# The third chunk of x loaded a second time and transposed by one product instead of two

**Trace summary.** How to read it: one execution, slowest core, us unless ns; L and a number is a source line. 1 busy time by engine, 2 the same in 40 slices (tenths; PEclk the granted TensorE clock), 3 DMA queues, 4 the chain that set the end, 5 groups by cost and what they waited for, 6 DMA issues and landing times.

```text
span 315.6 us, 8849 instructions
## 1 busy us (share of the span) xinstructions
PE 304.4 (96%) x2306; PEld 295.2 (94%) x2306; DVE 271.4 (86%) x1867; ACT 273.6 (87%) x1160; POOL 212.4 (67%) x373
## 2 busy tenths in 40 slices
PE   7999889999999999999999999999999999998976
PEld 7897789888999999999999999999999999998965
DVE  7938747988899998999899989998989899998894
ACT  3636679999999999999999999999999999999941
POOL 3164347488878797878878897879777977675210
PEclk9999979999999999999999999999999999999998
DMA  7991000000120212021202011010202120010101
GB/s 213 350 295 25 3 1 13 2 0 3 34 62 25 62 33 65 24 63 33 64 24 61 29 39 56 23 58 20 62 24 64 33 64 23 24 32 23 40 23 64
DMA packets 15129, 17.01 MB, mean 54 GB/s; under 512 B 2592, under 2 KB 14536, under 8 KB 15080
## 3 DMA queue, kind: packets, MB, share of 16 engines
q1 hardware_dynamic: 15040, 16.38, 17.4%
q10 hardware_dynamic: 40, 0.07, 0.1%
HBM read 10.55 MB, written 5.24 MB: 50 GB/s over the span
## 4 chain that ended last, share of the span: by engine, by line
PE 86%; DVE 5%; ACT 4%; DMA 2%; POOL 1%; issue 1%; SPq 0%; POOLq 0%; DVEq 0%
PE gv_ps L1092 24%; PE mi_ps L1127 13%; PE mi_ps L1051 12%; PE sc_ps L1071 11%; PE et_ps L1079 10%; PE mi_ps L1105 3%; ACT e_sb L627 2%; PE mi_ps L1029 2%; PE gv_ps L1209 2%; DMA place_ctx<-in_ctx 2%; DVE place_ctxT L796 1%; PE gv_ps L1176 1%; PE sc_ps L1188 1%; PE mi_ps L1234 1%; PE mi_ps L1031 1%; PE et_ps L1209 1%
## 5 line engine op out<-in xcount | busy, mean ns | idle before, releaser
L627 ACT ACTIVATE e_sb<-sc_ps,negmax 128x60 f32<-128x60 f32 x640 | 153.2, 355 | 6.3 <-DVE negmax L788 5.0
L796 DVE CUSTOM_DVE_ANT_0 place_ctxT<-gv_ps,e_sb 128x60 f32<-128x60 f32 x640 | 100.8, 213 | 18.6 <-PE gv_ps L1092 17.0
L1092 PE MATMUL gv_ps<-tab,place_w 128*128 128x160 f32 x640 | 113.7, 300 | 0.0
L1092 PEld LDWEIGHTS gv_ps<-tab,place_w 128*128 128x128 f32 x640 | 94.5, 190 | 1.6 <-ACT place_w L645 0.7
L1071 PE MATMUL sc_ps<-km,qs 128*128 128x256 f32 x320 | 77.1, 323 | 0.0
L645 ACT COPY place_w<-et_ps 128x256 f32<-128x256 f32 x160 | 68.9, 431 | 0.3
L1079 PE MATMUL et_ps<-ident,e_sb 128*128 128x128 f32 x320 | 61.9, 275 | 3.9 <-ACT e_sb L627 3.6
L788 DVE TENSOR_REDUCE negmax<-sc_ps 128x4 f32<-128x240 f32 x160 | 63.4, 396 | 0.0
L796 DVE DVE_READ_ACCUMULATOR2_ANT quad<- 128x1 f32 x640 | 52.4, 82 | 0.0
L636 ACT COPY fin<-gv_ps 128x80 f32<-128x80 f32 x160 | 44.1, 276 | 7.2 <-DVE quad L796 5.9
L1071 PEld LDWEIGHTS sc_ps<-km,qs 128*128 128x128 f32 x320 | 48.5, 192 | 0.2 <-issue 0.2
(11 more groups left out here) (180 smaller groups left out, 564.1 us busy)
## 6 DMA issues: line engine op xcount, KB each, us to landing
x_nat<-in_x SPq DMA_DIRECT2D x16, 320.0 KB, 3.2
out<-place_w SPq DMA_DIRECT2D x32, 160.0 KB, 1.8
place_ctx<-in_ctx SPq DMA_DIRECT2D x4, 256.0 KB, 4.1
place_w<-in_L_xattn_W_v SPq DMA_DIRECT2D x1, 640.0 KB, 6.6
place_w<-in_L_xattn_W_k SPq DMA_DIRECT2D x1, 640.0 KB, 7.9
place_w<-in_L_xattn_W_k_ip SPq DMA_DIRECT2D x1, 640.0 KB, 8.5
place_w<-in_L_xattn_W_v_ip SPq DMA_DIRECT2D x1, 640.0 KB, 9.7
place_ctxT<-in_L_xattn_W_out SPq DMA_DIRECT2D x1, 640.0 KB
```

The lines of the kernel that those rows point to most:

```text
L627: last = nc.scalar.activation(e_sb[:, slot, TOK * j:TOK * j + T], sc_ps[:, bank, TOK * j:TOK * j + T], ACT.Exp, bias=negmax[:, slot, j:j + 1])
L796: last = v.tensor_tensor_reduce(out=junk[:, u % 2, j, 0:T], in0=gv_ps[:, u % 2, TABW * j:TABW * j + T], in1=e_sb[:, u % ERING, TOK * j:TOK ...
L1092: last = mm(gv_ps[:, u % 2, 2 * TABW * r:2 * TABW * r + 2 * TABW], eT[:, u % TRING, P * r:P * r + P], tab[:, b % 2, h:h + 2, :].rearrange( ...
```

**Old kernel.**

| what | value |
|---|---|
| timed runs | 315.75 us median (313.99, 315.75, 316.29) |
| profiled execution, its own time | 317.4 us |
| its span in the profile | 315.6 us |
| busy over the span: TensorE, ScalarE, VectorE, GpSimd | 304.4, 273.6, 271.4, 212.4 us |
| busy from 100 to 160 us (60 us): TensorE, ScalarE, VectorE | 60.00, 57.86, 54.87 us |
| granted TensorE clock, mean | 0.989 |
| mean DMA rate over the span | 54 GB/s |
| transfer of x, 320 KB, issue to landing | 3.2 us |
| chain that ended last: TensorE, VectorE, ScalarE | 86%, 5%, 4% of the span |

**Reference program.**

```python
B, S, C = 8, 512, 320          # x; context: 64 tokens of 512, the last 4 are "ip" tokens; 20 heads of 16
q = heads(x @ W_q)
k_t, v_t = heads(text @ W_k), heads(text @ W_v)
probs_t = softmax(q @ k_t.T * 16 ** -0.5)
text_out = probs_t @ v_t
k_ip, v_ip = heads(ip @ W_k_ip), heads(ip @ W_v_ip)
qsem = l2norm(probs_t @ text)
fused = q @ k_ip.T * 16 ** -0.5 + 0.5 * (qsem @ l2norm(ip).T)
probs_ip = softmax(fused) * mask
out = (text_out + probs_ip @ v_ip) @ W_out + b_out + x
```

**Modification.** A tile `x_third` of two slots is added. For each half it takes columns 256 to 319 of the half's two tiles side by side, so that its 128 columns are the third chunk of tile 0 and then of tile 1. One transpose of it then gives tile 0 in PSUM partitions 0 to 63 and tile 1 in partitions 64 to 127, 128 columns each, where before two transposes wrote 256 columns into partitions 64 to 127. `x_hi` and `x_low` read it as two instructions of 128 columns each. The 16 additional transfers of 64 KB are issued by SyncE next to the transfers of x; a slot of `x_third` is filled again when the transpose that read it is done.

```diff
--- before.py
+++ after.py
@@ -116,6 +116,7 @@
         wo_parts = sb("wo_parts", [P, 2, 2, C], F32R)
         mask_sb = sb("mask_sb", [P, TILES])
         x_nat = sb("x_nat", [P, XRING, 2, C])
+        x_third = sb("x_third", [P, 2, P])
 
         ident = sb("ident", [P, P])
         head_of_row = sb("head_of_row", [P, HPC])
@@ -188,6 +189,7 @@
         in_wkip, in_wvip, in_wo, in_ip = sem("in_wkip"), sem("in_wvip"), sem("in_wo"), sem("in_ip")
         in_mask = sem("in_mask")
         in_x = [sem(f"in_x{n}") for n in range(XRING)]
+        in_x3 = [sem(f"in_x3_{n}") for n in range(2)]
         y_stored = [sem(f"y_stored{n}") for n in range(YRING)]
         consts_step, ident_made, consts_made, zeros_made = (
             sem("consts_step"), sem("ident_made"), sem("consts_made"), sem("zeros_made"))
@@ -335,7 +337,15 @@
         def _(sp):
             for q in range(PAIRS):
                 sp.dma_start(ctx_nat[:, q, :], ctx_tokens.rearrange("(q b) t e -> q (b t) e", b=2)[q]).then_inc(in_ctx[q], DMA)
+            def load_third(half):
+
+                if half >= 2:
+                    sp.wait_ge(xT_done, 2 * half - 2)
+                sp.dma_start(x_third[:, half % 2].rearrange("p (t c) -> p t c", t=2),
+                             x_half(half)[:, :, 2 * P:C]).then_inc(in_x3[half % 2], DMA)
+
             sp.dma_start(x_nat[:, 0], x_half(0)).then_inc(in_x[0], DMA)
+            load_third(0)
             sp.dma_start(wv, w_v.rearrange("(c p) n -> p c n", p=P)).then_inc(in_wv, DMA)
             sp.dma_start(wk, w_k.rearrange("(c p) n -> p c n", p=P)).then_inc(in_wk, DMA)
             def load_square(nat, w, loaded, copies):
@@ -349,8 +359,10 @@
             sp.dma_start(wvip, w_v_ip.rearrange("(c p) n -> p c n", p=P)).then_inc(in_wvip, DMA)
             load_square(wo, w_out, in_wo, (0,))
             sp.dma_start(mask_sb[:], ip_mask.rearrange("(t p) -> p t", p=P)).then_inc(in_mask, DMA)
+            load_third(1)
             for half in range(1, XRING):
                 sp.dma_start(x_nat[:, half], x_half(half)).then_inc(in_x[half], DMA)
+            load_third(2)
 
             def place_u(b):
 
@@ -367,7 +379,9 @@
             sp.dma_start(u_nat[127:128], b_out.rearrange("(a b c) -> a b c", a=1, b=1).to_broadcast([1, B, C])).then_inc(u_shared, DMA)
             sp.wait_ge(u_copied, 3)
             place_u(0)
+            load_third(3)
             sp.wait_ge(u_copied, 5)
+            load_third(4)
 
             for t in range(ALL_TILES):
                 sp.wait_ge(y_made, t + 1)
@@ -375,6 +389,7 @@
                 half = t // 2 + XRING
                 if t % 2 == 1 and half < ALL_HALVES:
                     sp.dma_start(x_nat[:, half % XRING], x_half(half)).then_inc(in_x[half % XRING], DMA)
+                    load_third(half)
                 if t % TILES == 0 and t // TILES + 1 < B:
                     place_u(t // TILES + 1)
             for s in range(YRING):
@@ -595,7 +610,9 @@
                 if n == 0:
                     nc.scalar.copy(xh[:, 0:2, :], ps.rearrange("p (c t) -> p c t", c=2)).then_inc(xT_hi, 1)
                 else:
-                    nc.scalar.copy(xh[0:64, 2, :], ps[64:P, 0:HALF]).then_inc(xT_hi, 1)
+                    for t in range(2):
+                        last = nc.scalar.copy(xh[0:64, 2, P * t:P * t + P], ps[64 * t:64 * t + 64, 0:P])
+                    last.then_inc(xT_hi, 1)
 
             def copy_q(half, m):
 
@@ -760,8 +777,10 @@
                     v.tensor_tensor(xl[:], ps.rearrange("p (c t) -> p c t", c=2), xh[:, 0:2, :].bitcast(F32),
                                     ALU.subtract).then_inc(xT_lo, 1)
                 else:
-                    v.tensor_tensor(xh[64:P, 2, :], ps[64:P, 0:HALF], xh[0:64, 2, :].bitcast(F32),
-                                    ALU.subtract).then_inc(xT_lo, 1)
+                    for t in range(2):
+                        last = v.tensor_tensor(xh[64:P, 2, P * t:P * t + P], ps[64 * t:64 * t + 64, 0:P],
+                                               xh[0:64, 2, P * t:P * t + P].bitcast(F32), ALU.subtract)
+                    last.then_inc(xT_lo, 1)
 
             def q_low(half, m):
                 dve.wait_ge(q_hi, q_lo_at(m, half)[1])
@@ -1023,12 +1042,13 @@
                 if before:
                     pe.wait_ge(*before)
                 ps = mi_ps[:, misc_bank(("x", n, half)), :]
-                for t in range(2):
-                    if n == 0:
+                if n == 0:
+                    for t in range(2):
                         for c in range(2):
                             last = tr(ps[:, HALF * c + P * t:HALF * c + P * t + P], x_nat[:, slot, t, P * c:P * c + P], ident[:])
-                    else:
-                        last = tr(ps[:, P * t:P * t + P], x_nat[:, slot, t, C - P:C], ident[:])
+                else:
+                    pe.wait_ge(in_x3[half % 2], DMA * (half // 2 + 1))
+                    last = tr(ps[:, 0:P], x_third[:, half % 2], ident[:])
                 last.then_inc(xT_done, 1)
 
             def q_project(half, m):
```

**Forecast.** TensorE was taken to set the pace, with ScalarE's longer copy now making it wait: 315.75 + 1.0 steady + 0.2 opening, about 316.9, taken as 316.6 us because part may be caught up; 8 in 10 between 314.2 and 318.6.

**After the run.** The kernel now needs 0.52% more time.

The changed kernel took 318.31 us (median of 15 runs, 316.57 to 319.15) against 316.39 us for the kernel before in 15 runs next to it (313.99 to 317.11). The ratio is 1.0052, 95% interval 1.0031 to 1.0072: slower by about 1.6 us by this ratio, and by 1.9 us between the two medians.

What follows compares the result with a forecast made beforehand.

Steps and rivals of the forecast that it cites:

- The sum: Whole kernel: 315.75 us before, plus 1.0 in the steady halves and 0.2 in the opening, about 316.9 us.
- one transpose is worth 0.11 us of TensorE: x's third chunk, each half: one of two transposes goes, 0.11 us of TensorE, 1.5 us over 14 halves.
- a second instruction costs about 140 ns on ScalarE and 174 on VectorE: Reads of the transposed third chunk: the fixed part, about 140 ns ScalarE, 174 VectorE, counted once more per half.
- ScalarE's second copy makes TensorE wait: Before the exponentials, each half: copy 0.14 us longer, so each half ends about 0.07 us later, 1.0 us over 14.
- the room of 0.07 us: Exponentials end 156.43, their transposes begin 156.54; with the copy 0.14 us longer, at about 156.61 at the earliest.
- VectorE costs 0.17 us once, in the opening: Opening, second half: VectorE's subtraction lies on the chain of waits, 0.17 us more.
- 1.0 us of steady loss: The 14 steady halves: each ends about 0.07 us later because TensorE waits behind ScalarE's longer copy.
- the second transfer of 64 KB per half costs nothing: Extra x transfers, in 256-byte pieces: requested about half a half's time or more ahead, so nothing counted.

**Why the prediction was right in the outcome and wrong about the cause.**

The main cause of the loss is VectorE. The new layout of the transposed chunk puts the two tiles into different partitions, so VectorE must subtract in two instructions; the pair takes 0.59 us instead of 0.43, and the first weight load of TensorE's q projection, which reads its result, starts 0.11 to 0.12 us after it ends, in both kernels. Every half gets 0.165 us longer (period 16.492 to 16.657 us). With the subtraction alone changed to such a pair, in the kernel before, the period was 16.659 us and the ratio 1.0048; with the second subtraction alone taken out of the changed kernel it took 315.72 us, ratio 0.9970.

The same subtraction also holds up VectorE's next maxima, and through them the next exponentials and their transposes on TensorE. That path is close, but it is not the one that binds: in the changed kernel these exponentials end at 157.86 us and their weights load at 157.96, 0.10 us later, where 0.05 us is enough when the exponentials are what TensorE waits for.

The forecast was 316.6 us with a range of 314.2 to 318.6, and the kernel took 318.31 (ratio 1.0052), so direction and range held. That was in part luck: the loss was put on ScalarE, where it hardly arose, at less than half its size, and the larger loss on VectorE was not seen. The sum also started from 315.75 us, the median of three runs, where 15 runs gave 316.39. Point by point:

- That one transpose is worth 0.11 us of TensorE, 1.5 us in all: the size was right, and so was the claim that it is not gained. The kernel before with a transpose left out took as long as before, ratio 1.0007, period unchanged. TensorE showed 100% busy in the profile here, but the exponentials end at 156.43 us and their transposes load their weights at 156.48, and the subtraction ends at 156.85 and the weights of the q projection load at 156.96. Both are waits, too short for the list of waits: with the transpose left out, TensorE came 0.11 us sooner to the exponentials' transposes, and their load still started 0.05 us after the exponentials' end.
- That a second instruction costs about 140 ns on ScalarE and 174 on VectorE: measured 0.54 against 0.37 us and 0.59 against 0.43, so 0.17 and 0.16 us. The estimate, the fixed part of a line through two lengths, was good for such pieces. It is not the price of every second instruction: a pair of subtractions that both read the same partitions took 0.50 us, 0.07 more than one.
- That ScalarE's second copy makes TensorE wait, 0.07 us per half: this is the step that failed. The 0.14 to 0.17 us more of ScalarE work reached the transposes of the exponentials as 0.04 us, because the first piece started 0.12 us after the copy ahead of it (154.25 to 154.37) where the one copy of before started 0.25 us after (154.87 to 155.12). Nor was there the room of 0.07 us between the exponentials and their transposes that the forecast took off the copy's 0.14: the weights load 0.05 us after the exponentials' end in both kernels. With ScalarE's second copy left out of the changed kernel the period stayed at 16.657 us. With one subtraction and two copies the gain was 0.04 us per half, not the transpose's 0.11, and TensorE then waits 0.17 us for the exponentials; so ScalarE seems to decide once VectorE is out of the way.
- That VectorE costs 0.17 us once, in the opening: this was its right size there, since the exponentials on the chain of waits started at 39.34 us before and at 39.48 after. But the same 0.16 us fall on TensorE in the steady halves too, which the forecast did not count, so it had 1.0 us of steady loss where the period gives 14 x 0.165 = 2.3 us at most. VectorE was passed over for its idle time (it was busy 54.87 of 60 us); its work between the addition of x to the output and the q projection, from 153.64 to 156.85 us, has hardly a gap (from 153.02 to 156.38 after the change), and that stretch was the place to look.
- That the second transfer of 64 KB per half costs nothing: right, the kernel before with it took 315.63 us, ratio 0.9987.

Counted in the traces, the loss is a little smaller than 2.3 + 0.14 = 2.4 us. From the start of the third chunk's subtraction in the second half to that in the last half, all at a granted clock of 1.00, it took 231.96 us in the kernel before with the second transfer added (37.99 to 269.95) and 234.05 in the changed one (38.34 to 272.39): 2.1 us, the opening's share included. The medians differ by 1.9. The granted clock plays into this: of the runs of the kernel before that have a clock beside them, 20 of 53 had a mean of about 0.989, 24 about 0.995 and 9 about 1.0, while of 15 runs after none had 0.989. At a clock of 1.0 the medians are 314.19 us before and 316.94 after (2.75 us apart), at 0.995 they are 315.87 and 318.41 (2.5 apart). The 0.4 to 0.65 us by which these exceed 2.1 are not accounted for. Why the changed kernel has fewer stretches at a lower clock was not tried and stays open.

The Trainium skill, page "VectorE: DVE Perf Modes", section "The TRN2 errata — SBUF-src ops pay a fixed extra latency per instruction", has (N+151)/0.96 ns for an fp32 tensor_tensor add of N columns, checked there at 512 and 2048. An estimate from it is 291 ns for 128 columns and 424 for 256. For these subtractions from PSUM the trace agrees, with 289 and 428 ns.

**What to carry to other kernels.**

When a producer is given fewer instructions by placing its results in more partitions, count the instructions of every consumer before anything else: here one transpose of 0.11 us less on TensorE cost 0.16 us on VectorE, and the consumer stood on the path. An engine that shows 100% busy may still wait a few hundredths of a microsecond at each join; set the end of every input beside the start of the weight load (not of the matmul) that needs it, and follow the chain over the engine with idle time elsewhere too.

**What the runs showed of the hardware.**

Two VectorE instructions of 290 ns in a row took 0.50 us when both read PSUM partitions 64 to 127, and 0.59 when the first read 0 to 63 and the second 64 to 127: the second then began only when the first was done. The two runs that show it are the kernel before with its subtraction split in two, and differ in nothing but these partitions; they needed 16.567 and 16.659 us per half. That is 0.09 us per pair, more than half of the loss. On ScalarE a pair of 266 ns copies, from partitions 0 to 63 and then 64 to 127, took 0.54 us, so it did not overlap either; whether the partitions are the reason is not shown, since no run had its pair in the same ones.

A wait of TensorE can be too short to be listed and still set the pace: it was busy for 60.00 of 60 us in the kernel before, and a transpose less (0.11 us per half) changed the period by nothing (16.492 us in both).

The Trainium skill, page "VectorE: DVE Perf Modes", section "Two Vector instructions with no wait between them", says that a Vector instruction is held until all earlier ones have finished if one of its inputs starts in another quadrant (a group of 32 partitions) than the last read of the same memory did; it calls this a model. By that rule the trace agrees, for PSUM reads: 0.59 us held, 0.50 us not.
